# Refilling the stack of context keys in two groups of four heads

## The edit

The stack is filled in two groups of four heads, each with a semaphore of its own (`keys_stacked[M][r]`), so a fill is twelve copies of half the size in place of six. For the second turn the first group is refilled once 26 cross chunks of the first turn have their scores, ahead of the self shift in the SyncE queue, and the second once all 52 have, where the whole refill stood. TensorE waits for a group at the first chunk that reads it. So that a group is a contiguous range of 64 partitions in `CKSPL`, the channels of the context-key weights and biases are put in another order on the host (group, channel, head in place of channel, head), and the sums of squares by head use a selection matrix of their own (`HCB`), which adds 32 columns to the constants and one small copy on VectorE.

```diff
-K_ID, K_BD, K_MS, K_MT, K_HS = 0, 128, 256, 384, 512
-NCONST = K_HS + 32
+K_ID, K_BD, K_MS, K_MT, K_HS, K_HC = 0, 128, 256, 384, 512, 544
+NCONST = K_HC + 32
...
-        HSB = sb("HSB", [P, 32], BF16)
+        HSB, HCB = sb("HSB", [P, 32], BF16), sb("HCB", [P, 32], BF16)
...
-        stacked = {n: sem(f"stacked_{n}") for n in SPL}
+        stacked = {n: sem(f"stacked_{n}") for n in ("q", "k", "cq")}
+        keys_stacked = [[sem(f"keys_stacked{M}_{r}") for r in range(NR // 2)] for M in range(NHALF)]
...
+            def stack_keys(M, groups):
+
+                for part, step in enumerate(SPLIT_AT):
+                    sp.wait_ge(split_ready["ck"], M * SPLIT_STEPS + step)
+                    for r in groups:
+                        for j, pair in enumerate(PAIRS):
+                            if pair[1] == part:
+                                load(CKS[16 * j:16 * j + 16, r * RH:(r + 1) * RH, :],
+                                     CKSPL[r * D * RH:(r + 1) * D * RH, part, :], keys_stacked[M][r])
+
...
-            stack("ck", 1, 0)
+            stack_keys(0, range(NR // 2))
             stack("cq", 0, 0)
             cross_shift(0)
             stack("q", 0, 0)
             stack("k", 1, 0)
             stack("cq", 0, 1)
+
+            sp.wait_ge(scores_ready, NCROSS // 2)
+            stack_keys(1, (0,))
             self_shift(0)
-
             sp.wait_ge(scores_ready, NCROSS)
-            stack("ck", 1, 1)
+            stack_keys(1, (1,))
             cross_shift(1)
 
             sp.wait_ge(scores_ready, NCH)
...
-            pool.wait_ge(stacked["ck"], 16 * BLK)
+            for r in range(NR // 2):
+                pool.wait_ge(keys_stacked[0][r], 16 * BLK)
             split_on(pool, CKF[:, :], CKF[:, :], CKSPL, split_ready["ck"], 1)
...
-                    last = pe.matmul(dst[32 * c:32 * c + 32, 0:hi - lo], HSB[:, :], SQK[M][:, lo:hi], start=True, stop=True)
+                    last = pe.matmul(dst[32 * c:32 * c + 32, 0:hi - lo], HCB[:, :], SQK[M][:, lo:hi], start=True, stop=True)
...
                 if c == 0:
                     pe.wait_ge(stacked["cq"], (M + 1) * 16 * BLK)
-                    pe.wait_ge(stacked["ck"], (M + 1) * 16 * BLK)
+                if c < NCROSS and c % (NCROSS // 2) == 0:
+                    pe.wait_ge(keys_stacked[M][c // (NCROSS // 2)], 16 * BLK)
                 if c == NCROSS:
                     pe.wait_ge(shift_loaded, (M + 1) * 16 * NSPLIT)
...
-    w = {n: halves(g[f"xattn_W{n}"]) for n in ("q", "k", "cq", "ck")}
+    groups = lambda w: w.reshape(-1, NHALF, HB // RH, RH, D).transpose(0, 1, 2, 4, 3).reshape(-1, NHALF, P)
+    w = {n: halves(g[f"xattn_W{n}"]) for n in ("q", "k", "cq")} | {"ck": groups(g["xattn_Wck"])}
```

More of the change, by code:

```diff
@@ L814, in cross_maxima @@
                     pe.wait_ge(stacked["cq"], (M + 1) * 16 * BLK)
-                    pe.wait_ge(stacked["ck"], (M + 1) * 16 * BLK)
+                    for r in range(NR // 2):
+                        pe.wait_ge(keys_stacked[M][r], 16 * BLK)
                     for n in range(NG - 1):
@@ L1141, in _ @@
                 norm(2, X1, XN, half(u), u)
-            for src, dst in ((ident, IDB), (CON[:, K_MT:K_MT + P], MTB), (CON[:, K_HS:K_HS + 32], HSB)):
+            for src, dst in ((ident, IDB), (CON[:, K_MT:K_MT + P], MTB), (CON[:, K_HS:K_HS + 32], HSB),
+                             (CON[:, K_HC:K_HC + 32], HCB)):
                 link(dve.tensor_copy(dst[:, :], src), False)
@@ L1442 @@
                    for f in range(NHALF)])
-    bias = {n: halves(g[f"xattn_b{n}"]).reshape(NHALF, P).T for n in ("q", "k", "cq", "ck")}
+    bias = {n: halves(g[f"xattn_b{n}"]).reshape(NHALF, P).T for n in ("q", "k", "cq")}
+    bias |= {"ck": groups(g["xattn_bck"]).reshape(NHALF, P).T}
     conv = g["ffn_conv_w"].reshape(HID, 3)
@@ L1453 @@
         [np.eye(P), i[:, None] // D == i[None, :] // D, np.where(i[None, :] > i[:, None], NEG, 0.0),
-         np.where(i[None, :] < i[:, None], NEG, 0.0), i[:, None] % HB == np.arange(32)[None, :]], axis=1).astype(np.float32)
+         np.where(i[None, :] < i[:, None], NEG, 0.0), i[:, None] % HB == np.arange(32)[None, :],
+         i[:, None] // (D * RH) * RH + i[:, None] % RH == np.arange(32)[None, :]], axis=1).astype(np.float32)
     shared = {
```

## The program it belongs to

```python
x = _layernorm(x + attn(x))                     # B=8, S=512, C=256
q, k, v = heads(x @ Wq + bq), heads(x @ Wk + bk), heads(x @ Wv + bv)      # 16 heads of 16
att = einsum('bhqd,bhkd->bhqk', q, k) / sqrt(16)                          # 512 x 512, causal
y = einsum('bhqk,bhkd->bhqd', softmax(where(causal, att, -inf)), v)
qc, kc, vc = heads(x @ Wcq + bcq), heads(ctx @ Wck + bck), heads(ctx @ Wcv + bcv)   # ctx: 1601 x 128
attc = einsum('bhqd,bhkd->bhqk', qc, kc) / sqrt(16)                       # 512 x 1601
y = y + einsum('bhqk,bhkd->bhqd', softmax(attc), vc)
x = _layernorm(x + y @ Wp + bp)
x = _layernorm(x + ffn(x))
```

## Where the time went without the edit

| | |
|---|---|
| time, median of 3 runs | 325.07 us (324.45 to 325.14) |
| the profiled execution | 325.76 us, span of the slowest core 324.0 us |
| spans of the eight cores | 319.7 to 324.0 us |
| granted TensorE clock, mean of each core | 0.921 to 0.935 |
| TensorE (PE) busy | 261.8 us, 81% |
| VectorE (DVE), ScalarE (ACT), GpSimd (POOL) busy | 186.3, 176.4, 58.1 us |
| the chain that ended last | PE 60%, DVE 20%, DMA 9% (DMA CKS<-CKSPL alone 7%), issue 4%, ACT 3% |
| idle time of TensorE before L838 (scores), cross matmuls | 16.7 us, of it 12.6 by DMA CKS<-CKSPL |

### One profiled run, no edit

How to read it: one execution, slowest core, us unless ns; L and a number is a source line. 1 busy time by engine, 2 the same in 40 slices (tenths; PEclk the granted TensorE clock), 3 DMA queues, 4 the chain that set the end, 5 groups by cost and what they waited for, 6 DMA issues and landing times.

```text
span 324.0 us, 4092 instructions; the slowest of 8 cores (319.7 to 324.0 us)
## 1 busy us (share of the span) xinstructions
PE 261.8 (81%) x1536; PEld 128.9 (40%) x1536; DVE 186.3 (57%) x400; ACT 176.4 (54%) x215; POOL 58.1 (18%) x51
## 2 busy tenths in 40 slices
PE   0794888999986699999999229999999997179453
PEld 0662676887642232232225102422321354144342
DVE  4059569957289874777502102167873025978896
ACT  1332137421555168788987107888889871017461
POOL 2399122044319000000000000000000000620012
PEclk9999599999999699999999758999999997669899
DMA  6999000997055850000039999000000000000001
GB/s 145 314 334 289 13 3 0 110 113 84 0 101 120 115 58 3 0 2 0 0 52 109 110 126 112 3 0 0 3 0 3 2 3 0 1 0 0 0 2 66
DMA packets 13209, 19.40 MB, mean 60 GB/s; under 512 B 1536, under 2 KB 10240, under 8 KB 13184
## 3 DMA queue, kind: packets, MB, share of 16 engines
q1 hardware_dynamic: 13184, 19.08, 33.8%
HBM read 8.86 MB, written 0.52 MB: 29 GB/s over the span
## 4 chain that ended last, share of the span: by engine, by line
PE 60%; DVE 20%; DMA 9%; issue 4%; ACT 3%; SPq 2%; POOL 1%; POOLq 0%; DVEq 0%
PE ps L838 16%; PE ps L869 16%; PE ps L659 8%; DMA CKS<-CKSPL 7%; PE ps L738 4%; PE ps L775 3%; PE ps L903 3%; DMA ARENA<-in_qkvT 3%; DVE ARENA L1113 2%; SPq L319 2%; DVE ARENA L1376 2%; DVE ARENA L1072 1%; DVE ARENA L1392 1%; PE ps L681 1%; DVE ARENA L148 1%
## 5 line engine op out<-in xcount | busy, mean ns | idle before, releaser
L577 ACT ACTIVATE ARENA<-ps 128x1024 f32<-128x1024 f32 (+3 forms) x128 | 121.9, 996 | 49.0 <-PE ps L838 43.7
L838 PE MATMUL ps<-ARENA,CKS 99*128 99x512 bf16 (+1 forms) x208 | 62.7, 390 | 16.7 <-DMA CKS<-CKSPL 12.6
L869 PE MATMUL ps<-ARENA,CVS 128*17 128x512 f32 (+1 forms) x416 | 55.3, 604 | 0.0
L402 POOL TENSOR_TENSOR RS<-VE,HALFP 128x2 f32<-128x2 f32 (+1 forms) x12 | 9.1, 759 | 199.5 <-DVE VE L1067 199.5
L838 PEld LDWEIGHTS ps<-ARENA,CKS 99*128 99x128 bf16 (+1 forms) x208 | 15.3, 100 | 71.3 <-ACT ARENA L577 43.8
L1291 DVE TENSOR_REDUCE ARENA<-ps 128x1 f32<-128x512 f32 (+3 forms) x64 | 29.2, 487 | 1.4
L659 PE MATMUL ps<-ARENA 128*128 128x256 f32 x112 | 26.4, 397 | 1.8 <-DMA ARENA<-in_qkvT 0.9
L1237 DVE COPY ARENA<-ps 128x512 f32<-128x512 f32 x8 | 5.5, 691 | 38.8 <-PE ps L869 38.8
L1289 DVE TENSOR_TENSOR ps<-ps,CON 128x128 f32<-128x128 f32 x64 | 16.5, 293 | 14.0 <-PE ps L903 14.0
L659 PEld LDWEIGHTS ps<-ARENA 128*128 128x128 f32 x112 | 22.2, 200 | 5.7 <-DMA ARENA<-in_qkvT 1.3
L775 PE MATMUL ps<-XT,WX 128*128 128x512 f32 x24 | 13.2, 685 | 3.3 <-DVE ARENA L1278 3.1
(11 more groups left out here) (162 smaller groups left out, 385.6 us busy)
## 6 DMA issues: line engine op xcount, KB each, us to landing
CKS<-CKSPL SPq DMA_DIRECT2D x12, 400.2 KB, 13.6
ARENA<-ARENA SPq DMA_DIRECT2D x24, 128.0 KB, 4.8
KS<-ARENA SPq DMA_DIRECT2D x12, 128.0 KB, 9.7
ARENA<-in_fc1T SPq DMA_DIRECT2D x1, 1024.0 KB, 12.5
ARENA<-in_fc2T SPq DMA_DIRECT2D x1, 1024.0 KB, 15.2
ARENA<-in_w1T SPq DMA_DIRECT2D x1, 1024.0 KB, 17.1
ARENA<-in_w2T SPq DMA_DIRECT2D x1, 1024.0 KB, 15.4
WX<-in_wB SPq DMA_DIRECT2D x2, 512.0 KB, 13.2
```

Of the source, the lines that this page charges most:

```text
L402: pool.tensor_tensor(RS[n][:, cols], VE[n][:, cols], HALFP[:, 0:k], ALU.pow).then_inc(rstd_ready[n], 1)
L577: act.activation(in_chunk(PB[n % NPB], rows, 0, w, len(heads), per), in_chunk(ps, rows, (n % 2) * 2 * BANK, w, len(heads), per), ACT.Exp). ...
L838: last = pe.matmul(ps[0:rows, dst:dst + w], k[0:SROWS, h, t * P:t * P + rows], q[0:SROWS, h, q0:S], start=True, stop=c < NCROSS)
L869: last = pe.matmul(acc[32 * j:32 * j + VA, q0:S], v[0:rows, t, h, :], PB[n % NPB][0:rows, src:src + w], start=t == 0, stop=t == tiles - 1)
```

## On the chip

New time over old: 0.962, so faster.

The changed kernel takes 313.1 us, median of 9 executions, against 325.09 us of 10 of the kernel before on the same chip: ratio 0.962, 95% interval 0.9604 to 0.9636, which is 12.4 us less (11.8 to 12.9). The spans of the eight cores lay between 319.7 and 324.0 us before and lie between 306.7 and 310.6 us after; their mean granted clocks lay between 0.921 and 0.935 and lie between 0.935 and 0.959.

A forecast was written before the change was run, and what follows sets the result against it. The prediction took TensorE's 12.61 us wait at the turn for the context-key stack's landing as the limit to remove: 325.07 - 12.6 - 1.5 + 0.5 = 311.5 us, range 309.5 to 315.

The forecast's parts named there:

- The step "the wait for the keys of 12.6 us goes": At the turn between head halves, TensorE's 12.61 us idle, ended by the context-key stack's landing, was to disappear.
- The step "half of the bytes needs 13 us and lands near 146 to 148, over 30 us early": First group's refill, issued at an estimated 133 us, needs at most 13 us and lands over 30 us before it is wanted.
- The step "the cold clock costs 1.5 us": Behind the turn, idle time left TensorE's scores and values matmuls slow; removing that gives about 1.5 us more.
- The step "0.5 us comes back, from the self stacks and the larger constants": Second turn's self stacks, read sooner, may cost up to 1 us, constants 0.1 at the start; the sum adds 0.5.
- The way to slower, copies of four heads at half the rate: Group two and self stacks would end near 216, the turn standing still 19 us, about 327 us; chance of slower 0.02.

## Looking back

### Why the prediction was right, and where its reason fell short

**The main cause.** The change gives back 12.4 us because only half of the refill is still issued just ahead of the turn between the two halves of the heads, and that half is down at 179.9 us, as TensorE gets there. Two things had stood behind the whole refill of 2.4 MB: the keys themselves, and a jump of TensorE over 129 matmuls, which took 13.5 us and ended as those copies ended. With the first group copied 29 us sooner both are over about 11 us earlier: the idle time went from 12.61 to 1.33 us, and the 1.50 us lost to the lower clock behind it went too. Both had to move. With both groups copied late and waited for one by one, the first group was down when TensorE came to it, and the kernel was as slow as before (343.4 against 343.8 us), 12.7 us of it in the jump. With the jump gone or made short as well, it took 6.9 us less than before. With the first group copied early and no jump it took 14.7 us less (329.1 against 343.8).

**The step "the wait for the keys of 12.6 us goes".** Near in size (11.28 us went), and incomplete in its reason. The prediction took the profile's releaser, the landing of the keys, for the cause; the jump ended 0.1 us ahead of it and would have kept the gap by itself. Matmuls that don't read the keys, put ahead of the wait for them but behind the jump, started only at 193.15 us. And the keys would have kept it by themselves too: with the jump left out, the kernel before took 327.3 against 327.1 us. That the same copies held up both, so that one change removed both, the prediction didn't know; in this its number was lucky.

**The step "half of the bytes needs 13 us and lands near 146 to 148, over 30 us early".** The first group left at 137.6, where 133 was estimated, and landed at 150.9, so 13.3 us after its issue and 30.8 us before the scores at 181.69. The second group landed at 179.9, as predicted (180). What the prediction didn't see is what the early start is for: not for the keys' own sake but to keep the copies out of the way of the jump and of the self stacks behind. With the start late and the jump gone, the first group landed just in time (177.1 us, scores at 177.14), but the self stacks landed at 200.3 us and their reader waited 4.83 us. The whole difference between early and late start without the jump is 7.8 us (14.7 against 6.9); what it consists of beyond this wait and the slower clock behind it was not followed up.

**The step "the cold clock costs 1.5 us".** Right: 1.50 us. The two scores, the eight values matmuls and the four scores behind them took 1.01, 1.48 and 1.58 us before, and take 0.59, 0.84 and 1.04 us after. The rows of the four scores, of before and of after:

```profile
195.09 1.58 PE L838 MATMUL ps<-ARENA,CKS 99*128 99x512 bf16 x4
```

```profile
182.98 1.04 PE L853 MATMUL ps<-ARENA,CKS 99*128 99x512 bf16 x4
```

Stretches of the kernel before (us, busy time of PE, PEld, DVE, ACT, POOL with counts, granted clock, share and GB/s of the copies) show the clock fall from 1.00 to 0.50 in the gap and come back while the copies still move over 110 GB/s:

```profile
174.00:182.00 8.00, 6.08 (x65) 2.88 (x64) 2.04 (x5) 5.19 (x6) 0.00 (x0) 1.00 1.06 113
186.00:190.00 4.00, 0.00 (x0) 0.00 (x0) 0.00 (x0) 0.00 (x0) 0.00 (x0) 0.50 1.02 112
194.00:198.00 4.00, 3.98 (x30) 0.92 (x22) 0.49 (x1) 2.65 (x3) 0.00 (x0) 0.72 1.13 128
198.00:202.00 4.00, 3.84 (x26) 1.16 (x26) 1.31 (x4) 3.64 (x5) 0.00 (x0) 1.00 1.00 112
```

So the slow stretch goes with the idle time and not with the copies. With 48 matmuls put in behind the gap it was the same: granted 0.53 in the first 4 us behind 12.46 us of idle time, and 1.00 in the next four, with copies at 120 GB/s.

**The step "0.5 us comes back, from the self stacks and the larger constants".** This term was mis-sized. The self stacks landed at 194.7 (195 predicted), and their reader waited for nothing: it came at 199.96 and not at 197. In the kernel before it stood at 212.50, so the 14 us by which it was to come sooner lead to 198.4 and not to 197. What stayed was the jump, with 1.33 us of idle time of the 2.23 us that it still takes, and no term of the sum had it. In the trace the gain is 11.28 + 1.50 = 12.8 us where 12.6 + 1.5 - 0.5 = 13.6 was predicted, and the time 313.1 where it was 311.5.

**The way to slower, copies of four heads at half the rate.** It did not happen: 13.3 us from first issue to last landing for half the bytes against 25.9 (166.6 to 192.5) for all of them. The copies of new shape alone, refilled and waited for as before, took 343.2 against 343.8 us. By its own terms (19 us of standstill on top of 311.0) this way leads to 330 us, where the prediction said 327.

**What the jump waits for.** The jump at the turn took 11.5 to 13.6 us with the full refill under way (32 cores of four kernels), 1.6 to 2.5 us in the changed kernel (16 cores of two profiles), and 0.22 us where one instruction is jumped over with the copies in full course. That points to the bringing in of code from afar. The Trainium skill, "Runtime: NRT & Kernel Launch", section "Instruction fetch mechanics", states the same: a taken branch whose target isn't in the current window forces a DMA fetch of the target page before execution can go on. The traces agree. They hold the packets that bring instructions, and those of queue 8, of 16 KB each, are TensorE's: there are 14 of them in every kernel with the long jump at the turn and 13 where it is left out or short. In the kernel before one of them ran from 188.74 to 190.66 us and the jump ended at 192.36, 1.70 us later; in the changed kernel one ran from 178.60 to 179.89 and the jump ended at 181.37, 1.48 us later. On all 48 cores the long jump ended 1.40 to 1.88 us after the end of such a packet, while it ended anywhere from 0.14 us ahead of the landing of the last keys to 2.83 us behind it. So what ends the jump is the packet and not the keys. The same packet ran late where nothing waited for it: with both groups late and the jump short it ran from 185.53 to 187.34 us, and TensorE had gone on at 177.16.

That the refill's copies keep this packet back is argued from its place: it started 24 us after the one before it with both groups late and the jump gone (185.49 after 161.46), and 14 us after it with the first group early and the jump gone (177.80 after 163.93). When it was asked for the traces don't tell. One row limits the rule: the same code before the first turn is jumped over too, at 96 us in the kernel before, and took 0.36 us; no packet of queue 8 ran meanwhile. Whether its target was already at hand there was not tried, so a far jump is not always dear. Nor was it tried what shortening the jump gives when the early refill is kept; only leaving it out was.

### What to carry to other kernels

When a wait ends with a large copy, ask what else stands behind that copy: here a jump of the engine far over unused code ended in the same microsecond, and the profile names only the last of the two. Later copies of the same queue stand behind it as well. Look at the duration of the branch instruction itself and at the packets that bring instructions, and put between the wait and the data an instruction that doesn't need the data; if it starts late too, the data are not the only cause. Copies that leave long before they are needed still pay where they keep the queue clear for what follows, so slack ahead of the reader is not by itself a reason to start them later.

### What the runs showed of the hardware that was not expected

- A branch of TensorE at one place took 0.22 us, 1.6 to 2.5 us or 11.5 to 13.6 us, by how far it went and by how many copies were under way, and ended 1.40 to 1.88 us behind a 16 KB instruction packet when it went far (48 cores); its load of the flag took 0.3 to 1.0 us in all kernels.
- The profile put one and the same kind of gap down to "DMA CKS<-CKSPL" in one kernel and to "issue" in another. In the kernel before with the jump left out it said "issue", though the keys landed at 192.9 us and the next matmul started at 193.0.
- The copies did not slow TensorE: with both groups late and the jump gone, two scores took 0.59 us at 177.14 with 112 GB/s of copies under way and the clock at 1.00, against 0.61 us in the changed kernel at 199.52, when the copies were down.
